# Time mix: the float16 casts of the expert weights on ScalarE instead of GpSimd, and another place for two of GpSimd's remainders

## What was changed

The cast of each part moves from GpSimd to ScalarE, which now waits for the landing of the part; GpSimd waits for the cast and forms the remainder alone. In ScalarE's order, parts 0 and 1 stand ahead of the group's exponentials, 2 and 3 behind the cast of x, and 4 to 7 at the end of the group (in the last group 2 to 7). On GpSimd, parts 2 and 3 move behind x's remainder; in the last group they move behind y's.

```diff
             def weights(i, n):
-                pool.wait_ge(w_loaded[n % 2], i * (16 * PARTS // 2) + 16 * (n // 2 + 1))
                 whi, wlo = (w[:, bass.ds(i * (PARTS * WCOLS) + n * WCOLS, WCOLS)] for w in (k.moe_hi, k.moe_lo))
-                nc.gpsimd.tensor_copy(whi, wraw[:, n % 2, :]).then_inc(w_pol.sem, 1)
-                wait(pool, w_pol, i, f"hi{n}")
+                wait(pool, w_sca, i, f"hi{n}")
                 nc.gpsimd.tensor_tensor(wlo, wraw[:, n % 2, :], whi, ALU.subtract).then_inc(w_pol.sem, 1)
 
             def body(i, front=True, second=True, end=True, score=True):
                 if end:
                     split_y(i - 1)
-                for n in range(4):
+                for n in range(2):
                     weights(i, n)
                 if front:
                     split(i + 1)
-                else:
+                    for n in range(2, 4):
+                        weights(i, n)
+                if not front:
                     split_y(i)
-                for n in range(4, PARTS):
+                for n in range(4 if front else 2, PARTS):
                     weights(i, n)
...
+            def weights_hi(i, parts):
+                for n in parts:
+                    act.wait_ge(w_loaded[n % 2], i * (16 * PARTS // 2) + 16 * (n // 2 + 1))
+                    whi = k.moe_hi[:, bass.ds(i * (PARTS * WCOLS) + n * WCOLS, WCOLS)]
+                    nc.scalar.activation(whi, wraw[:, n % 2, :], ACT.Copy).then_inc(w_sca.sem, 1)
...
             def body(i, front=True, second=True, end=True, score=True):
+                weights_hi(i, range(0, 2))
                 exponents(i, score)
                 if front:
                     turned(i + 1)
                 lead_exponent(i)
                 if front:
                     split(i + 1)
+                    weights_hi(i, range(2, 4))
                 gates(i)
...
                 round_y(i)
                 if end:
                     copy_out(i - 1, i)
+                weights_hi(i, range(4 if front else 2, PARTS))
```

More of the change, by code:

```diff
@@ L178, in time_mix_stage @@
         b_pol = Steps(sem("back_pool"), ["lo_y"])
-        w_pol = Steps(sem("weights_pool"), [w + str(n) for n in range(PARTS) for w in ("hi", "lo")])
+        w_sca = Steps(sem("weights_scalar"), [f"hi{n}" for n in range(PARTS)])
+        w_pol = Steps(sem("weights_pool"), [f"lo{n}" for n in range(PARTS)])
         w_loaded = [sem(f"w_loaded{r}") for r in range(2)]
@@ L409, in _ @@
         def _(act):
-            for s in (f_sca, s_sca, b_sca, e_sca, t_sca, s_sca_kept):
+            for s in (f_sca, s_sca, b_sca, e_sca, t_sca, s_sca_kept, w_sca):
                 s.start(act)
+            def weights_hi(i, parts):
[3 more added lines that the diff above has]
+                    nc.scalar.activation(whi, wraw[:, n % 2, :], ACT.Copy).then_inc(w_sca.sem, 1)
             def root(i, which, steps, done):
```

## What the kernel has to compute

```python
def _timemix(x, ...):
    xn = (x - mean) * jax.lax.rsqrt(var + LN_EPS) * ln_scale + ln_bias
    prev = jnp.concatenate([jnp.zeros_like(xn[:, :1]), xn[:, :-1]], axis=1)
    kx, vx, rx = (xn * m + prev * (1.0 - m) for m in (mix_k, mix_v, mix_r))
    r, k, v = jax.nn.sigmoid(rx @ Wr), kx @ Wk, vx @ Wv
    # over t: q = max(k + first, p), exponentials, num and den, wkv = num / den
    return x + (r * wkv) @ Wo
...
g = jnp.einsum('nh,ehi->eni', h, w_gate)
u = jnp.einsum('nh,ehi->eni', h, w_up)
y = jnp.einsum('eni,eih->enh', jax.nn.silu(g) * u, w_down)
```

## Baseline

| what | value |
|---|---|
| time, median of 3 (lowest to highest) | 1674.73 us (1672.15 to 1676.69) |
| the profiled execution's own time, its span | 1677.45 us, 1675.2 us |
| busy over the span: PE, DVE, ACT, POOL | 84%, 65%, 47%, 52% |
| casts of the weights (L288, POOL), 64 of them | 48.4 us busy, 757 ns mean |
| remainders of the weights (L290, POOL), 64 of them | 75.2 us busy, 1174 ns mean |
| idle time of POOL before the casts, ended by the DMA of `tm_wraw` | 71.1 us |
| a load of `tm_wraw`, issue to landing, median | 2.4 us |
| 129 to 160 us: busy PE, DVE, ACT, POOL | 25.69, 23.51, 21.17, 21.59 us of 31 |
| ScalarE in the last group: `outT` copy of group 6, start and length | 260.51 us, 1.06 us |
| ScalarE in the last group: table load for the last root, start | 270.47 us |
| first instruction of the next stage on ScalarE | 283.14 us |

### Its profile

One profiled execution on the slowest core, in us unless ns is written; L12 is line 12 of the kernel. 1 busy time (PEld: TensorE's weight loads), 2 busy tenths in 40 slices (PEclk: granted clock), 3 DMA queues, 4 the chain that ended last, 5 costly groups with the idle time before them and its releaser, 6 DMA issues. The chain is left out here.

```text
span 1675.2 us, 35856 instructions
## 1 busy us (share of the span) xinstructions
PE 1413.0 (84%) x10378; PEld 921.0 (55%) x10379; DVE 1087.8 (65%) x2630; ACT 786.9 (47%) x1583; POOL 863.1 (52%) x730
## 2 busy tenths in 40 slices
PE   5887773599998999999944788888898996999997
PEld 2444442377776677777733455555555553666654
DVE  6988875756565677777746667676666663545555
ACT  5776764244443555555522534535454542434443
POOL 2766662556564688887850565665676771000000
PEclk9898895799999999999977899999999997999999
DMA  8546543133233688888872200200000000000000
GB/s 263 160 151 217 190 161 134 55 111 108 103 109 115 126 145 140 144 144 142 140 175 88 76 2 2 76 1 2 1 2 2 1 1 0 13 13 13 25 13 26
DMA packets 101417, 142.01 MB, mean 85 GB/s; under 512 B 10832, under 2 KB 82896, under 8 KB 100944
## 3 DMA queue, kind: packets, MB, share of 16 engines
q1 hardware_dynamic: 74448, 103.01, 19.8%
q0 software_dynamic: 26880, 37.83, 12.9%
HBM read 59.42 MB, written 77.18 MB: 82 GB/s over the span
## 5 line engine op out<-in xcount | busy, mean ns | idle before, releaser
L1661 POOL TENSOR_TENSOR moe_lo<-moe_lo,moe_hi 128x512 f32<-128x512 f32 x192 | 252.8, 1332 | 187.4 <-ACT moe_lo L1856 185.0
L1330 POOL DMA_INDIRECT acc<-ex_y,ex_token x144 | 224.9, 1562 | 70.6 <-issue 44.7
L1856 ACT ACTIVATE moe_lo<-ps 128x512 f32<-128x512 f32 x192 | 114.3, 597 | 179.2 <-PE ps L1772 177.4
L1907 DVE TENSOR_REDUCE at_top<-ps 128x2 f32<-128x512 f32 (+1 forms) x204 | 130.5, 680 | 68.9 <-PE ps L1726 67.0
L989 POOL DMA_INDIRECT slots<-sh_rows,sh_slot x128 | 123.4, 964 | 88.0 <-DVE sh_slot L1116 54.5
L1767 PE MATMUL ps<-at_q,moe_hi 128*128 128x512 f16 x384 | 120.4, 397 | 27.9 <-ACT moe_lo L1856 18.6
L2101 POOL COPY ff_xc<-x 128x1024 f32 x9 | 10.3, 1139 | 219.4 <-PE ps L2114 210.1
L1355 ACT ACTIVATE ex_sil<-ps 128x176 f32<-128x176 f32 x146 | 46.3, 317 | 151.0 <-PE ps L115 151.0
L113 PE MATMUL ps<-tm_xhi,l_hi 128*128 128x512 f16 x192 | 81.4, 424 | 41.1 <-POOL tm_xlo L282 29.1
L113 PE MATMUL ps<-ff_xhi,l_hi 128*128 128x512 f16 x256 | 98.0, 383 | 2.4 <-DVE ff_xlo L2195 2.4
L114 PE MATMUL ps<-ff_xhi,l_lo 128*128 128x512 f16 x256 | 97.9, 382 | 0.0
(11 more groups left out here) (291 smaller groups left out, 4425.2 us busy)
## 6 DMA issues: line engine op xcount, KB each, us to landing
ex_rows<-slots SPq DMA_DIRECT2D x150, 144.5 KB
slots<-x SPq DMA_DIRECT2D x72, 289.0 KB, 4.5
tm_wraw<-in_moe SPq DMA_DIRECT2D x64, 186.0 KB, 2.4
acc<-x SPq DMA_DIRECT2D x16, 512.0 KB, 5.7
moe_lo<-acc SPq DMA_DIRECT2D x8, 1024.0 KB, 6.9
acc<-x SPq DMA_DIRECT2D x35, 128.0 KB, 7.4
x<-tm_res SPq DMA_DIRECT2D x8, 512.0 KB, 3.4
moe_hi<-acc SPq DMA_DIRECT2D x4, 1024.0 KB, 10.7
```

The source lines that it names most:

```text
L1330: nc.gpsimd.indirect_dma_start(k.d_acc[s % ACCS], bass.IndirectOffsetOnAxis(token[:, s:s + 1], 0), y[:, s % YRING, :], None, compute_op=AL ...
L1661: nc.gpsimd.tensor_tensor(pr[:, v % RING_P, :], ex[:, v % RING_E, :], bias[:, g, t - kt, :, :].rearrange("p r n -> p (r n)"), ALU.mult)\
L1856: nc.scalar.activation(ex[:, v % RING_E, :], ps[:, 3 + v % 2, :], ACT.Exp, scale=SCALE)\
L1907: nc.vector.tensor_reduce(top[:, t, g, r0:r0 + heads], ps[:, 1 + u % 2, :].rearrange("p (r n) -> p r n", r=heads), AX_X, ALU.max).then_inc ...
```

## Forecast, written ahead of the run

Time mix was taken as bound by waits going round the engines, with load latency now ahead of ScalarE's exponents: some 43 us in six groups, about 9 to group 1, 10 at the end, about 60, trimmed to 57: 1732 us, range 1708 to 1750.

## Timing with the edit

Slower: a run takes 4.2% more time than it did.

The changed kernel takes 1744.42 us (median of 4, 1743.86 to 1745.54), against 1675.52 us for the kernel before in the same rounds: a ratio of 1.0415, with a 95% interval of 1.0397 to 1.0434. It is slower by 69 us. The span of the profiled execution went from 1675.2 to 1742.5 us.

What follows compares the result with a forecast made beforehand.

Steps and rivals of the forecast that it cites:

- the exponents would come about 37 us apart: Time mix, group to group: loop from exponents to exponents about 37 us against 29.6, 7 us in each of six groups.
- the sizes of the terms: Loop between exponents: 10.8 (x's cast) + 3.1 (remainders) + 14.4 (to part 5's landing) + 8.5 (two rounds) + 0.5 us (cast).
- this one path: Time mix: x's cast, remainders, load 4, zeroing writes, load 5, parts 5 to 7 and 1, then exponents; about 37 us.
- The way to group 1: Time mix, before group 1's exponents: a loss of about 9 us.
- The last group: End of time mix: parts 2 to 7 ahead of the last root, 282 against 270.5 before, another 10 us.
- The step: Last group, ScalarE: reaches parts 2 to 7 at about 261.6; 1 + 14.4 + 4.3 + 0.5 us later is 282.
- The total of 57 us: Whole kernel: 43 us in six groups, 9 to group 1, 10 at the end, about 60, less a few.
- an allowance: Whole loss: a few us taken off about 60 for loads landing sooner once the queue is emptier, leaving 57.
- GpSimd had time to spare: Time mix, GpSimd: it waited 9.29 us for part 5, so busy time taken off it is worth little by itself.
- The saving that was to come from an earlier remainder of x: Time mix, if parts had landed: x's remainder at 157.2 instead of 158.05, y's some 3 us sooner; up to 2.5 us.
- The rival that the kernel would become faster: Seven groups, parts landed whenever ScalarE comes to them: up to 2.5 us in each, about 1657 us; chance of faster 0.03.

## Review

### Why the prediction was right, and where it was off

The main cause of the 69 us of loss is that ScalarE, whose exponents every group waits for, now waits for the loads of the expert weights ahead of them: in one group it spent 9.97 us on six casts that are 3.1 us of work. With the casts on ScalarE alone and GpSimd's order left as it was, the kernel took 1746.99 us, the whole loss. With the changed kernel's casts left in place but the loads given eight buffers instead of two for seven of the eight groups, it took 1686.63 us, and the groups came 29.3 us apart again instead of 37.2. The same eight buffers in the kernel before changed nothing (1675.20 us).

ScalarE does its instructions in the order of its program. The profile shows it: the exponents' input lay ready at 169.7 us, and they began at 178.45, right behind the cast of part 1, which had waited for its load. The Trainium skill says the same in "PSUM — Partial Sum Buffer", section "Engine vs sequencer instructions": the queues of ScalarE, VectorE and GpSimd are strict FIFO. The trace agrees, with 8.7 us.

Point by point:

- That the exponents would come about 37 us apart, instead of 29.6, held (37.2), and so did the sizes of the terms. In one group of the changed kernel x's cast ended 11.5 us behind the start of the exponents (178.45 to 189.93; predicted 10.8), x's remainder and part 2's took 3.1 us more (to about 193.1; predicted 3.1), load 4, the zeroing writes and load 5 took 13.7 us (to part 5's cast at 206.82; predicted 14.4), and two rounds of cast, remainder and load took 9.05 us (to the next exponents at 215.87; predicted 9.0). Together 37.4 us.
- That this one path sets the distance held only just. In front of part 5's cast, where the path through the zeroing writes ends, ScalarE waited 0.41 us in this group and at most 1.35 us in the six, so its own work up to there was nearly as long. With the casts on ScalarE and GpSimd's order put back, load 4 went out earlier and part 5 was not waited for, and the groups were still 38.3 us apart. What both kernels share is the end of the path: the waits for parts 6, 7, 0 and 1.
- The way to group 1 was put at 9 us, without a working, and took 9.7.
- The last group was put at 10 us and took 14.5. Here both the size and the gate were wrong. The step said that the late casts of parts 2 to 7 would stand ahead of the last square root on ScalarE. They did, but the root waited another 2.95 us for VectorE, and VectorE for a DMA: the store of x of group 6 stands behind load 7 in the queue's order, and VectorE's last sum overwrites the buffer that this store reads. The profile of the changed kernel has VectorE idle for 23.96 us in front of that sum, ended by this DMA, against 10.19 us before. The store was issued 45.9 us behind the last exponents instead of 31.4, which is the 14.5 us. The zeroing writes, which follow load 4 and stand ahead of this store in the queue's order, began 30.1 us behind the exponents instead of 14.1, as part 2's remainder now stood behind y's (317.16 to 319.24) and behind ScalarE's last copies; the prediction had left y's remainder out of the sum.
- The total of 57 us was short of the 70 us that the stage lost by rounding down, by an allowance and by 3 us in the last group. The terms of a group add up to 37.3 us, so 7.7 us more than before and 46 us in six groups, where 7 and 43 were used; 282 less 270.5 is 11.5 us in the last group, where 10 was used. With 9 us for the way to group 1 that is 67 us. The rounded terms gave 62, called about 60, and a few microseconds were then taken off because loads might land sooner in an emptier queue. They did, by 0.7 us in the group read, but x's cast came 0.7 us later. The six groups measured 45.8 us.
- That GpSimd had time to spare, since it once waited 9.29 us for part 5 of the weights, was wrong, though the time did not hang on it here. With its order alone changed, the casts still its own, the kernel took 1715.66 us. The idle time belonged to a path that runs from y's remainder through parts 0 to 2, load 4, the zeroing writes, load 5 and parts 5 to 7 back to y's remainder: in the kernel before 31.0 us in the turn with this wait and 30.8 us in the next, a little longer than a group. Putting x's remainder (2.1 us) into it made it 32.9 us, and the groups 33.7 us apart. The saving that was to come from an earlier remainder of x never came in that run: it started at 176.77, held by parts 0 and 1, 5.9 us after x's cast.
- The rival that the kernel would become faster, by up to 2.5 us in seven groups if every part had landed when ScalarE comes to it, was worth almost nothing. The changed kernel with eight buffers has just that in groups 0 to 6, and they came 29.3 us apart, 0.2 us less than in the kernel before.
- The two losses do not add (40 and 71 us alone, 69 together). That fits paths round the same group of which only the longest counts.

The Trainium skill, in "Perfetto Trace Analysis", section "Optimization Strategy", says that the same gap coming back for a stretch, on the engine that should be saturated, can mean too few buffers for the next tile. ScalarE in the changed kernel agrees, as the engine that the groups wait for: eight buffers took 58 us out. In the kernel before, a gap of 5 to 10 us came back in groups 1 to 6 on GpSimd, which is not that engine, and eight buffers gave nothing.

### What to carry to other kernels

Before work is moved from an engine with idle time to a busier one, look at what that work waits for: an instruction that waits for a DMA holds up everything behind it on its engine, and here six casts with 3.1 us of work took 10 us of ScalarE's time ahead of the exponents, and each group became 7.6 us longer. Put such work behind what the other engines wait for, or give the loads enough buffers that they have landed; one line that took two casts behind the exponents gave back 25 us of 69. And idle time in front of a DMA wait is slack only if the engine isn't part of the path that releases that same DMA: follow the path round until it closes, and compare its length with the period of the loop.

### What the runs showed of the hardware

A cast of 128 x 372 on GpSimd took 0.49 us in most places and 2.49 us where one of VectorE's scans with two SBUF inputs ran at the same time, and the subtraction behind it 2.67 instead of 0.89 us. In the kernel before with GpSimd's order alone changed, such a cast started at 171.49 and its subtraction at 174.14, and VectorE's two scans ran from 171.29 to 176.13:

```profile
171.29 2.40 DVE L584 TENSOR_TENSOR_SCAN tm_bsum<-tm_c 128x1024 f32<-128x1024 f32 x1
173.62 2.51 DVE L584 TENSOR_TENSOR_SCAN tm_pmax<-tm_c,tm_c2v 128x1024 f32<-128x1024 f32 x1
```

The Trainium skill, "SBUF — State Buffer", section "SBUF: two separate sides", has it that the ports which VectorE and GpSimd share are locked for a whole instruction by the one that starts first, and that a VectorE operation with two SBUF inputs takes this lock against a GpSimd operation that reads SBUF. The trace agrees: the cast that began 0.20 us into the first scan ended 0.29 us after it. All 64 of ScalarE's casts of the same size took 0.50 to 0.52 us, and the weights' remainders, which the change lets fall elsewhere, sank from 1174 to 936 ns in the mean. So the change takes 16 us out of GpSimd's busy time in the remainders. What that is worth in the kernel's time no run here shows by itself.
